# Product keys: sixteen tiles normalised on two engines, the turns ahead of the value projections, and fewer fillers

## What was changed

ScalarE normalises tiles 1, 3, 6, 8, 11 and 13 as rstd * x + (-mean * rstd), for which VectorE makes the shift in one small operation more; VectorE normalises the other ten. TensorE issues key projections, turns, value projections, then 6 fillers in the key bank instead of 14 in the value bank. ScalarE stores the key projection ahead of the turned block, and the value projections between the batch norm's root and the scaled input. `OwnNorm.turn`, used four times later, issues 5 fillers instead of 8.

```diff
@@ norm_vector
     own.settle(dve.reciprocal(rstd, std))
+    if nm.shared:
+        dve.scalar_tensor_tensor(mean2, mean, -1.0, rstd, ALU.mult, ALU.mult).then_inc(nm.shift_ready, 1)
     for t in range(NT):
+        if t in nm.shared:
+            continue
         dve.tensor_scalar(k.XN[:, t, :], nm.src[:, t, :], mean[:, t:t + 1], rstd[:, t:t + 1],
                           ALU.subtract, ALU.mult).then_inc(nm.xn_ready, 1)
+def norm_shared(act, k, nm):
+
+    act.wait_ge(nm.shift_ready, 1)
+    for t in nm.shared:
+        act.activation(k.XN[:, t, :], nm.src[:, t, :], ACT.Identity, bias=k.mom[:, 0, t:t + 1],
+                       scale=k.mom[:, 7, t:t + 1]).then_inc(nm.xn_shared, 1)
@@ norm_tensor
-        pe.wait_ge(nm.xn_ready, t + 1)
+        if t in nm.shared:
+            pe.wait_ge(nm.xn_shared, nm.shared.index(t) + 1)
+        else:
+            pe.wait_ge(nm.xn_ready, t + 1 - sum(u < t for u in nm.shared))
@@ OwnNorm.turn
-        keep_busy(pe, self.k, 0, 8)
+        keep_busy(pe, self.k, 0, 5)
@@ product_keys, scalar
-            prep.store_projections(act)
+            norm_shared(act, k, nm)
+            prep.store_key_projection(act)
             act.wait_ge(nm.xt_turned, 1)
             act.activation(k.XT[:, 0:S], PS[:, 0, 0:S], ACT.Copy).then_inc(nm.xt_ready, 1)
             act.wait_ge(bn_var, 1)
             act.activation(bstd[:, 0:1], mv[:, 1:2], ACT.Sqrt, bias=k.eps[:, 0:1]).then_inc(bn_std, 1)
+            prep.store_projections(act)
             act.wait_ge(bn_ready, 1)
@@ product_keys, tensor
-            prep.project(pe)
+            prep.project_keys(pe)
             norm_tensor(pe, k, nm)
-            pe.wait_ge(prep.vt_stored, 1)
-            keep_busy(pe, k, prep.VT_BANK, 14)
+            prep.project_values(pe)
+            pe.wait_ge(prep.kt_stored, 1)
+            keep_busy(pe, k, prep.KT_BANK, 6)
             pe.wait_ge(xb_ready, 1)
             pe.wait_ge(prep.k2_stored, 1)
             pe.wait_ge(prep.v2_stored, 1)
```

More of the change, by code:

```diff
@@ L181, with __init__ @@
 class Norm:
-    def __init__(self, k, name, src, turn=True, counted=False):
+    def __init__(self, k, name, src, turn=True, counted=False, shared=()):
+        self.shared = shared
+        self.shift_ready, self.xn_shared = k.sem(f"{name}_shift_ready"), k.sem(f"{name}_xn_shared")
         self.k, self.src, self.turn = k, src, turn
@@ L1641, with project_keys @@
     KT_BANK, VT_BANK, K2_BANK, V2_BANK, FOLD_BANK = 4, 5, 6, 7, 6
-    def project(self, pe):
+    def project_keys(self, pe):
         k, PS = self.k, self.k.PS
@@ L1650, in project, with project_values @@
         mm.then_inc(self.kt_ready, 1)
+    def project_values(self, pe):
+        k, PS = self.k, self.k.PS
+        ctx = k.ctxT[:, 0:C]
         for c in range(8):
@@ L1681, in fold_values, with store_key_projection @@
         mm.then_inc(self.vw_ready, 1)
+    def store_key_projection(self, act):
+        act.wait_ge(self.kt_ready, 1)
+        act.activation(self.KT.rearrange("p c n -> p (c n)"), self.k.PS[:, self.KT_BANK, :],
+                       ACT.Copy).then_inc(self.kt_stored, 1)
     def store_projections(self, act):
         k, PS = self.k, self.k.PS
-        act.wait_ge(self.kt_ready, 1)
-        act.activation(self.KT.rearrange("p c n -> p (c n)"), PS[:, self.KT_BANK, :], ACT.Copy).then_inc(self.kt_stored, 1)
         act.wait_ge(self.vt_ready, 1)
@@ L1732, in product_keys @@
     nc, PS, RB, RC = k.nc, k.PS, k.RB, k.RC
-    nm, prep = Norm(k, "l1f", k.X, counted=True), Prepared(k)
+    nm, prep = Norm(k, "l1f", k.X, counted=True, shared=(1, 3, 6, 8, 11, 13)), Prepared(k)
     k.prep = prep
```

## What the kernel has to compute

```python
x = x + _L1_ffn_ref(_layernorm(x, axis=-1), ...)

def _L1_ffn_ref(inputs, bn_gamma, bn_beta, w_q, keys_p, down, up):
    x = inputs.reshape(b * s, d)
    mean = x.mean(axis=0)
    var = x.var(axis=0)
    xn = (x - mean) * jax.lax.rsqrt(var + EPS) * bn_gamma + bn_beta
    q = (xn @ w_q.T).reshape(b, s, 2, NH, KD).transpose(2, 0, 1, 3, 4)
    sim = jnp.einsum('pbnhd,hkpd->pbnhk', q, keys_p)
    scores, idx = jax.lax.top_k(sim, K)
    ...
    hmid = jnp.einsum('bnd,bnhkd->bnhk', inputs, wd)
    hmid = jax.nn.sigmoid(sc) * jax.nn.gelu(hmid, approximate=False)
    return jnp.einsum('bnhk,bnhkd->bnd', hmid, wu)
```

## Baseline

| | before |
|---|---|
| time, median of 3 (lowest to highest) | 492.37 us (489.06 to 498.61) |
| time of the profiled execution | 491.2 us |
| its span, slowest core (all cores) | 489.5 us (481.9 to 489.5) |
| TensorE busy | 421.6 us (86%) |
| VectorE busy | 331.3 us (68%) |
| ScalarE busy | 207.8 us (42%) |
| GpSimd busy | 146.6 us (30%) |
| mean granted TensorE clock of that core | 0.932 |

### Its profile

The page is one execution under the profiler, slowest core; times in us unless marked ns, Lnnn a source line. Parts: engine busy times, 40 slices in busy tenths (PEclk is TensorE's granted clock), DMA queues, the critical chain, the costliest instruction groups (busy, mean ns, idle before and its releaser), DMA issues. The chain is left out here.

```text
span 489.5 us, 8722 instructions; the slowest of 8 cores (481.9 to 489.5 us)
## 1 busy us (share of the span) xinstructions
PE 421.6 (86%) x3127; PEld 349.3 (71%) x3127; DVE 331.3 (68%) x838; ACT 207.8 (42%) x358; POOL 146.6 (30%) x178
## 2 busy tenths in 40 slices
PE   4938985699999999989999959687779998799997
PEld 4737983479989998755555549585568886697885
DVE  5764958637866665589999867886366554738463
ACT  1434332346656662346555532865145313143310
POOL 3540000264434412766665213897000000100000
PEclk9869996689999999999999985989899999999999
DMA  7896012022222331110100593000392730000650
GB/s 180 228 301 252 2 30 59 17 48 60 62 54 61 62 43 38 38 29 23 33 23 23 197 341 155 3 1 0 129 328 74 219 125 0 1 0 2 141 209 11
DMA packets 23562, 44.13 MB, mean 90 GB/s; under 512 B 3824, under 2 KB 14000, under 8 KB 21600
## 3 DMA queue, kind: packets, MB, share of 16 engines
q1 hardware_dynamic: 21248, 38.91, 25.5%
q0 software_dynamic: 2272, 4.66, 4.5%
HBM read 39.69 MB, written 3.87 MB: 89 GB/s over the span
## 5 line engine op out<-in xcount | busy, mean ns | idle before, releaser
L449 PE MATMUL PS<-identf 128*128 128x128 f32 x446 | 63.0, 303 | 7.5 <-PEq L298 3.4
L449 PEld LDWEIGHTS PS<-identf 128*128 128x128 f32 x446 | 60.9, 219 | 9.7 <-issue 9.1
L922 POOL DMA_INDIRECT RB<-l0f_xn_rows,RB x39 | 37.0, 950 | 102.2 <-DVE RB L819 60.6
L1027 DVE TENSOR_TENSOR l0f_hid_rest<-PS,l0f_hid_high 128x512 fp32r<-128x512 f32 x39 | 27.0, 692 | 26.4 <-ACT l0f_hid_high L1007 23.5
L960 PE MATMUL PS<-l0f_parts,l0f_hid_high 128*128 x156 | 41.4, 300 | 1.5 <-DVE l0f_hid_rest L1027 1.3
L1213 POOL DMA_INDIRECT RB<-l0f_y_rows,RB x32 | 31.5, 984 | 25.3 <-DMA l0f_y_rows<-RB 17.8
L961 PE MATMUL PS<-l0f_parts,l0f_hid_rest 128*128 x156 | 38.1, 279 | 0.0
L2111 ACT ACTIVATE RB<-PS 128x512 f32<-128x512 f32 (+1 forms) x33 | 19.4, 590 | 39.5 <-PE PS L2090 39.5
L1862 POOL TENSOR_TENSOR RB<-RW 128x1024 f32<-128x1024 f32 x16 | 30.9, 1967 | 5.9 <-ACT RW L1834 5.9
L960 PEld LDWEIGHTS PS<-l0f_parts,l0f_hid_high 128*128 128x128 f32 x156 | 29.3, 188 | 2.4 <-issue 2.4
L1001 ACT ACTIVATE RB<-PS 128x512 f32<-128x512 f32 x39 | 23.3, 598 | 17.5 <-issue 11.5
(11 more groups left out here) (412 smaller groups left out, 1019.4 us busy)
## 6 DMA issues: line engine op xcount, KB each, us to landing
l0f_y_rows<-RB SPq DMA_DIRECT2D x39, 64.0 KB
l0f_whole<-in_w SPq DMA_DIRECT2D x4, 512.0 KB, 12.4
l0f_whole<-in_w_row SPq DMA_DIRECT2D x4, 512.0 KB, 14.5
l0f_whole<-in_w SPq DMA_DIRECT2D x1, 2048.0 KB, 23.3
RA<-in_wg SPq DMA_DIRECT2D x2, 1024.0 KB, 15.9
RA<-in_wu SPq DMA_DIRECT2D x2, 1024.0 KB, 18.3
RA<-in_wd SPq DMA_DIRECT2D x2, 1024.0 KB, 20.4
RC<-in_wg SPq DMA_DIRECT2D x2, 1024.0 KB, 9.6
```

The source lines that it names most:

```text
L449: pe.matmul(k.PS[:, bank, 0:P], k.identf[:], k.identf[:], start=True, stop=True)
L922: pool.indirect_dma_start(out=self.XG[n % self.RING], out_offset=None, in_=self.xn_rows, in_offset=bass.IndirectOffsetOnAxis(ap=z.index_u[ ...
L1027: dve.tensor_tensor(self.HL[n % 2], self.hid_bank(n), self.HH[n % 2], ALU.subtract).then_inc(self.hl_ready, 1)
```

## Measured

Run time stayed within half a per cent, down by 0.42%.

| | before | after |
|---|---|---|
| time, median of 42 runs each | 491.94 us | 488.79 us |
| ratio of after to before, 95% interval | | 0.9958 (0.9938 to 0.9977) |
| span of the slowest core, profiled execution | 489.5 us | 484.3 us (all cores 477.9 to 484.3) |
| GpSimd, TensorE busy on that core | 146.6, 421.6 us | 147.6, 419.7 us |

The kernel became 0.4% faster, some 2.1 us by the ratio (491.94 x 0.0042) and 3.2 us by the difference of the medians. The two differ because the ratio and its interval, and the mean core spans further down, leave out executions or dies that ran over 1% longer at a lower clock.

A forecast was written before the change was run, and what follows sets the result against it. TensorE's order of work and its half clock were taken to bound the kernel where the change acts. Scores 3.5 us earlier plus 0.3 us from fewer fillers made 3.8 us, so 488.6 us from 492.37; range 485.3 to 491.8.

The forecast's parts named there:

- TensorE's order, not VectorE's tiles, holds the turns back: Stage of the change: VectorE has normalised sixteen tiles by 298.7, but TensorE starts turning at 299.24, behind the value projections.
- The aggregate comes 4.4 us earlier: Batch statistics: with turns from about 294.6 to 298.3, the aggregate comes near 299.9 instead of 304.29.
- Not all of it arrives, since the value projections and their stores now stand behind the turns: Value projections and small companions (4.6 us) follow the turns, stores precede input scaling; scores start near 302.8, 3.5 us earlier.
- The clock rises about four us behind the earlier turns: TensorE's clock rises near 299 instead of about 303.6; if it stays at 303.6, scores start only 1.4 us earlier.
- The strongest way to the other side: TensorE waits between turns and the clock stays half through the scores: Waits and fewer fillers keep half clock through scores and following products (another 5 us): 494 us; no separate chance given.
- VectorE needs 385 ns a tile: After the change VectorE keeps ten tiles, 3.85 us by 385 ns each, and is through near 296.7.
- Scores to additions as before: GpSimd's additions follow the scores either way; before, scores came at 306.35 and the first addition at 308.25.
- Fewer fillers ahead of the later first turns spare 0.1 us each, 0.3 in all: Four later places: eight fillers took 2.06 us, ending about when the second tile was ready; fewer spare perhaps 0.1 us each.

## Afterwards

### Why the prediction was right, and where a step was off

The main cause of the measured outcome: TensorE turns the tiles 4.6 us earlier, straight behind the key projections, and is fed without a gap by two engines, so batch statistics, clock rise and scores all come earlier. The aggregate ends 8.7 us after the key projections began instead of 13.3, the scores start at 11.4 instead of 15.1, and GpSimd's chain of sixteen additions starts 3.5 us earlier. Where both kernels ran on one chip, the mean span of a core fell from 485.7 to 482.2 us; another pair, from two series of runs, has 485.6 and 481.5.

The forecast was 488.6 us and the median 488.79. That they lie so near is in part luck: the forecast took 3.8 us off 492.37, the median of three runs, where 42 runs gave 491.94, and the ratio of these runs puts the gain at 2.1 us, a little over half of it. The gain inside the stage is what was forecast well.

Point by point:

- *TensorE's order, not VectorE's tiles, holds the turns back.* Right. With the six tiles on ScalarE but the old order, all tiles were ready 2.7 us ahead of the first turn and the scores started at 15.15 us as before.
- *The aggregate comes 4.4 us earlier.* Right: 4.7.
- *Not all of it arrives, since the value projections and their stores now stand behind the turns.* Right: 4.7 us at the aggregate were 4.0 at the scaled input and 3.75 at the scores, where the forecast had 3.5. The last step has a cause that the forecast left out. On five of eight cores the scores start 0.95 us after the scaled input does, instead of 0.65 as on the other three and before, because the six fillers ahead of them are still running.
- *The clock rises about four us behind the earlier turns.* Right on five of eight cores, where it came 4.7 to 5.1 us behind the first turn (before: 3.1 to 4.4). On the other three it came earlier than forecast, 1.8 to 2.9 us behind it. The Trainium skill, "TensorE: Matmul & The Clock Gate", section "What's actually happening", says that the point of the rise depends on where in a free-running window the work begins, and varies between runs. The trace agrees: between equal cores of one execution the rise lay 5.3 to 8.5 us after the first key projection.
- *The strongest way to the other side: TensorE waits between turns and the clock stays half through the scores.* It did not happen in the changed kernel, but it is real, and it shows what the split is for. With the new order and all sixteen tiles on VectorE, the aggregate still ended 3.1 us earlier than before. But the turns waited 0.4 us in their middle, the clock stayed half on seven of eight cores until 14.8 to 16.7 us after the key projections began, the value projections took 3.5 instead of 2.5 us and the six fillers 2.9 instead of 1.6. The scaled input was ready at 13.4 us, the scores started at 15.1 behind the fillers, and nothing was gained: ratio 1.0036 (0.9994 to 1.0079). On the eighth core the clock rose at 7.9 us and the scores came at 12.7. On all 56 cores of the seven profiled executions with both the new order and the split, it rose 5.2 to 8.6 us after the first key projection. So the split keeps the clock's rise early. That it does so by closing the gap is likely, not shown: the eighth core's turns waited longer, 0.7 us in all. Neither part of the change gains by itself; together they do.
- *VectorE needs 385 ns a tile.* The mean of the old group was misread. It held two long tiles, of 1409 and 1227 ns, each of which ended just behind an operation of GpSimd (of 1.88 and 1.04 us), and fourteen of about 335, which start 0.26 us apart. In the changed kernel the small shift operation meets the first of the two instead and takes 1.37 us, and ten tiles take 2.64 us. The Trainium skill, "GPSIMD Engine Reference", section "1. Specifications", says that GpSimd shares its SBUF interfaces with VectorE and that they contend where VectorE's instruction has two SBUF inputs; the shift has two, and the trace agrees. For the two long tiles the rows show only that they end with GpSimd's operations. The error cost nothing, by luck: shift and tiles together took 3.93 us where the forecast had 3.85 for the tiles, and TensorE's own 3.6 us for the turns set their end.
- *Scores to additions as before.* Slightly off: on five of eight cores the additions now wait for GpSimd itself, whose work on the value projections ended at 300.32 where the stored scores were there at 299.90. That is the step from 3.75 to 3.49 us.
- *Fewer fillers ahead of the later first turns spare 0.1 us each, 0.3 in all.* This step failed. The second tile, not the fillers, ended last: from the first row statistics until the turned tiles begin to be stored the stages take 2.41 us with eight and with five, and no less with none (2.41 to 2.50). What the fillers do is to hold the clock. With none of them the kernel took 1.6% more than before, and all eight profiled cores were at half clock in the scores of attention 3, one of the four later stages. With five, two of 32 profiled cores were, at 3.9 us each; one of them was the slowest core of the changed kernel's profile. With eight, none of 48 was. Five alone, put into the kernel before, made it 0.5% slower (1.0012 to 1.0096), but the split alone, with eight, read 1.1% slower on the same chip without a cause that I can name, so this is weak support. Side by side on one chip, five and eight could not be told apart (0.9926 and 0.9895, intervals overlapping), so whether five cost anything stays open.

So the sum of 3.8 us compares with 3.4 to 4.1 in the mean of the cores and 2.1 us (1.1 to 3.1) by the ratio of the runs of the result. The time is that of the slowest of eight cores, which lay 4.5 us above the median core in the changed kernel's runs of the result and 3.5 in runs of the kernel before on another occasion. That would lose part of the gain of every core in the maximum. But where both kernels ran on one chip, the slowest core lay 4.2 us above the median core after and 4.4 before, and the time fell by 0.7% (0.9926). So why the 42 runs show less is open, and that the fillers are the reason is not shown.

### What to carry to other kernels

When two pieces of independent work share an engine, put the one that a long chain waits for first, and then see that it is fed without gaps: here reordering alone gained nothing, since TensorE waited for tiles and stayed at half clock for some 7 us longer on seven of eight cores, and feeding alone gained nothing either. Before cutting or adding fillers, look at what is last at that point. Where something else is, as the second tile ahead of the later first turns, they cost nothing and hold the clock. Where the work is ready before they end, as the scaled input was in the stage of the change, they hold it up: by 0.3 us on five cores of the changed kernel, and by 1.6 us with the new order alone. With a time that is the slowest of eight cores, compare the distribution of the single cores' spans too, as a rare loss on one core can hide a gain on all.

### What was not expected of the hardware

- The clock rose during turns. On one core of the changed kernel, which had done 3.4 us of key projections at half clock before them, these rows show the turns, and the windows the clock:

```profile
292.34 2.81 PE L262 MATMUL PS<-identf,XN 128*128 128x128 f32 x16
```

```profile
293.00:294.00 1.00, 1.00 (x6) 1.00 (x5) 1.00 (x5) 1.00 (x3) 0.00 (x0) 0.50 1.08 434
294.00:295.00 1.00, 1.00 (x11) 1.00 (x10) 0.93 (x3) 0.85 (x3) 0.34 (x1) 0.92 0.98 401
```

  Before the change, 8.0 us of unbroken projections had not raised it on any core. These rows don't show by themselves that the turns raised it here. The Trainium skill, "TensorE: Matmul & The Clock Gate", section "Part 4: PE-mode transpose", says that full clock doesn't engage for transposes. This trace differs, with the clock full from 294.16 us while turns ran until 295.15, and the measurement decides.
- A clock of 0.01 less in a core's mean went with 3.2 us more of its span, over the 280 core spans of 35 executions of the changed kernel (correlation -0.89). Most of the difference between cores here goes with where the clock happened to fall.
